# Four-layer selective scan and expert FFN on one core: delta on GpSimd, three and a half products with B there, a new order inside a step, another order of the loads and of the last scatters

**Trace summary.** How to read it: one execution, slowest core, us unless ns; L and a number is a source line. 1 busy time by engine, 2 the same in 40 slices (tenths; PEclk the granted TensorE clock), 3 DMA queues, 4 the chain that set the end, 5 groups by cost and what they waited for, 6 DMA issues and landing times. The chain is left out here.

```text
span 3858.7 us, 37088 instructions
## 1 busy us (share of the span) xinstructions
PE 3295.1 (85%) x8972; PEld 1454.8 (38%) x8972; DVE 3455.8 (90%) x2525; ACT 2333.2 (60%) x3512; POOL 3369.3 (87%) x1563
## 2 busy tenths in 40 slices
PE   2889989899898988999889998999988999886276
PEld 1333333333333333333333333333333333334276
DVE  0999999999999999999999999999999999998145
ACT  1666666666666666666666666666666666662044
POOL 0999999999999999999999999999999999995457
PEclk9999999999999999999999999999999999997588
DMA  7333333333333333333333333333333333332111
GB/s 192 94 94 103 102 103 102 93 104 106 105 102 93 102 103 103 103 93 107 105 103 102 91 103 103 102 104 93 103 102 100 102 94 99 103 100 71 33 53 54
DMA packets 223507, 378.24 MB, mean 98 GB/s; under 512 B 25222, under 2 KB 52233, under 8 KB 222896
## 3 DMA queue, kind: packets, MB, share of 16 engines
q1 hardware_dynamic: 218928, 367.25, 33.0%
q0 software_dynamic: 4352, 8.47, 0.7%
HBM read 358.17 MB, written 17.97 MB: 97 GB/s over the span
## 5 line engine op out<-in xcount | busy, mean ns | idle before, releaser
L1065 POOL TENSOR_TENSOR ch<-h_state,c_bcast 128x1024 f32<-128x1024 f32 x1024 | 2462.5, 2422 | 237.3 <-DVE h_state L879 234.4
L879 DVE TENSOR_TENSOR_SCAN h_state<-ps_decays,dbu 128x1024 f32<-128x1024 f32 x1024 | 2317.3, 2278 | 76.3 <-ACT ps_decays L720 76.3
L487 PE MATMUL ps_sum<-ch,ident_sb 128*128 128x512 f32 x4096 | 1920.3, 596 | 21.2 <-DVE gated L851 20.6
L720 ACT ACTIVATE ps_decays<-delta,a_sb 128x510 f32<-128x510 f32 x2048 | 1322.2, 679 | 934.7 <-DVE h_state L879 932.5
L487 PEld LDWEIGHTS ps_sum<-ch,ident_sb 128*128 128x128 f32 x4096 | 763.1, 190 | 848.7 <-issue 816.8
L868 DVE TENSOR_TENSOR dbu<-du,ps 128x1024 f32<-128x1024 f32 x768 | 922.3, 1201 | 31.5 <-PE ps L479 31.5
L1075 POOL TENSOR_TENSOR dbu<-du,b_bcast 128x1024 f32<-128x1024 f32 x256 | 602.8, 2355 | 0.1
L479 PE MATMUL ps<-bc_parts,sel_sb 96*128 96x512 bf16 x768 | 296.0, 385 | 274.7 <-DVE dbu L868 273.6
L416 PE MATMUL ps<-layer_in,w_tap_sb 128*128 128x512 f32 (+3 forms) x1024 | 483.4, 595 | 3.0 <-ACT sp_relu L702 1.4
L416 PEld LDWEIGHTS ps<-layer_in,w_tap_sb 128*128 128x128 f32 x1024 | 195.8, 191 | 251.0 <-issue 249.2
L479 PEld LDWEIGHTS ps<-bc_parts,sel_sb 96*128 96x128 bf16 x768 | 74.1, 97 | 568.6 <-DVE dbu L868 402.0
(11 more groups left out here) (115 smaller groups left out, 2047.4 us busy)
## 6 DMA issues: line engine op xcount, KB each, us to landing
c_bcast<-bc_hbm SPq DMA_DIRECT2D x1024, 256.0 KB, 3.3
b_bcast<-bc_hbm SPq DMA_DIRECT2D x256, 256.0 KB, 4.0
sorted_x<-zero_rows SPq DMA_DIRECT2D x1, 4680.0 KB, 44.6
c_bcast<-sorted_x SPq DMA_DIRECT2D x18, 260.0 KB, 2.8
x_stage<-in_x SPq DMA_DIRECT2D x16, 256.0 KB, 4.1
bc_hbm<-dt_rows SPq DMA_DIRECT2D x64, 64.0 KB, 3.1
h_state<-in_conv_w SPq DMA_DIRECT2D x1, 2048.0 KB, 8.4
h_state<-in_w SPq DMA_DIRECT2D x1, 2048.0 KB, 8.6
```

The source lines that it names most:

```text
L487: last = pe.matmul(ps_y[h], ident_sb[:, :], ch[:, n % RING, h, :], start=(n == 0), stop=(n == D_STATE - 1))
L720: act.activation(ps_decays[:, n % 2, h * T:(h + 1) * T].rearrange("p (s t) -> p s t", s=SPT)[:, :, 1:SEQ], delta[:, k % 2, h, :].rearrange ...
L879: dve.tensor_tensor_scan(h_state[:, n % RING, :], ps_decays[:, n % 2, :], dbu[:, n % RING, :], 0.0, ALU.mult, ALU.add).then_inc(scanned, 1)
L1065: pool.tensor_tensor(ch[:, n % RING], h_state[:, n % RING, :].rearrange("p (h t) -> p h t", h=HALVES), c_bcast[:, n % C_RING, :].unsqueeze ...
```

**Old kernel.**

| | before |
|---|---|
| median of 3 runs | 3862.51 us |
| profiled execution, its own time | 3860.51 us |
| span of the profile | 3858.7 us |
| mean granted TensorE clock | 0.971 |
| VectorE busy | 3455.8 us (90%) |
| GpSimd busy | 3369.3 us (87%) |
| TensorE busy | 3295.1 us (85%) |
| ScalarE busy | 2333.2 us (60%) |
| moved by DMA | 378.24 MB, 98 GB/s |

**Task.**

```python
def _mamba_layer(x, wi, cw, cb, wx, wdt, bdt, Alog, Dp, wo):    # D_INNER 256, D_STATE 16
    u, z = jnp.split(jnp.einsum('bld,ed->ble', x, wi), 2, axis=-1)
    u = _silu(_causal_conv(u, cw, cb))                          # 4 taps
    x_dbl = jnp.einsum('bld,ed->ble', u, wx)                    # dt (64), Bm (16), Cm (16)
    delta = softplus(jnp.einsum('blr,dr->bld', dt, wdt) + bdt)
    dA  = jnp.exp(jnp.einsum('bld,dn->bldn', delta, -jnp.exp(Alog)))
    dBu = jnp.einsum('bld,bln->bldn', delta * u, Bm)
    # h = dA_t * h + dBu_t ;  y_t = sum_n h[n] * C_t[n]
    return jnp.einsum('bld,ed->ble', (ys + u * Dp) * _silu(z), wo)

for i in range(4):
    h = _mamba_layer(h, ...)
x = _layernorm(x + h)
route = sigmoid(x @ Wr + br)                                    # best of 8 experts, y * max_prob
x = _layernorm(x + out)
```

**Patch.** It forms delta on GpSimd. GpSimd's states are 2, 4, 8 and 12 where they were 2, 6, 9 and 12, and of state 2 it forms only the second half; VectorE forms the first. The places of the preparatory work among the 16 states move, and z's second half goes from PSUM through Silu with no copy. The loads are issued in another order; TensorE starts with tile 0 alone; the residual is loaded tile by tile and the padding zeroed in nine parts during the steps. The scatter of the last but one group is split around the last group's norm.

```diff
-AT_U0 = (14, 15)
+AT_U0 = (13, 15)
-AT_SILU = 4
-AT_X, AT_HIGH = 6, 6
+AT_SILU = 3
+AT_X, AT_HIGH = 5, 6
-AT_REST, AT_MID, AT_REST2, AT_LOW = 7, 8, 8, 9
-AT_DELTA, AT_PARTS = 9, 10
-AT_EXP, AT_LN = 11, 12
-AT_SUM, AT_DU = 12, 12
+AT_REST, AT_MID, AT_REST2, AT_LOW = 6, 6, 7, 7
+AT_DELTA, AT_PARTS = (7, 9), 9
+AT_EXP, AT_LN = 10, 10
+AT_SUM, AT_DU = 9, 11
-ON_POOL = (2, 6, 9, 12)
-SKIP_AT = 4
-ON_DVE = tuple(n for n in range(D_STATE) if n not in ON_POOL)
-POOL_AHEAD = 3
+ON_POOL = (2, 4, 8, 12)
+SHARED = 2
+SKIP_AT = 10
+ON_DVE = tuple(n for n in range(D_STATE) if n not in ON_POOL or n == SHARED)
+POOL_AHEAD = 4
+ZERO_PARTS, ZERO_FROM = 9, 9
+RESIDUAL_PER_STEP = 2
...
 # sync
+            sp.dma_start(x_stage[:, 0], x_t[0]).then_inc(x_loaded[0], 16)
+            for dst, src in ((ident_sb[:, :], ident), (w_u_sb[:, 0:1], w_u[:, 0:1]), (conv_place(0, 1), conv_rows(0, 1)),
+                             (chan_sb[:, :, :, :], chan)):
+                sp.dma_start(dst, src).then_inc(w_first, 16)
+            # the ten others count on w_loaded; then x_t[1] and b_r
-            sp.dma_start(residual[:, :, 0:D_MODEL], x.rearrange("s (b p) d -> p (s b) d", p=P)).then_inc(residual_loaded, 16)
-            sp.dma_start(sorted_x.ap().rearrange("(b p) d -> p b d", p=P),
-                         zero_rows[:, :].unsqueeze(1).to_broadcast([P, sorted_blocks, ROW])).then_inc(pad_zeroed, 16)
...
+                for t in range((s - 1) * RESIDUAL_PER_STEP, s * RESIDUAL_PER_STEP):
+                    if 0 <= t < tiles:
+                        load_residual(t)
+                if ZERO_FROM <= s < ZERO_FROM + ZERO_PARTS:
+                    zero_part(s - ZERO_FROM)
...
 # tensor, start
-            pe.wait_ge(w_loaded, 16 * WEIGHT_DMAS)
-            for p in range(STREAMS - 1):
-                project_in(p, p)
+            pe.wait_ge(w_first, 16 * FIRST_DMAS)
+            project_in(0, 0)
             pe.wait_ge(taps_ready, D_CONV)
             pe.wait_ge(skip_made, 1)
             for h in range(HALVES):
                 project_u(0, 0, h)
                 finish_u(0, 0, h)
+            pe.wait_ge(w_loaded, 16 * WEIGHT_DMAS)
...
             for h in range(HALVES):
                 project_delta(0, 0, h)
+            for p in range(1, STREAMS - 1):
+                project_in(p, p)
...
 # scalar
+                act.wait_ge(z_mm, 2 * p + 2)
+                act.activation(z_gate[:, k % 2, 1, :], ps_j[:, :], ACT.Silu).then_inc(z_taken, 1)
+                act.wait_ge(z_taken, 2 * p + 1)
+                act.activation(z_gate[:, k % 2, 0, :], z_raw[:, :], ACT.Silu).then_inc(z_ready, 1)
...
 # vector
-                dve.tensor_tensor(dbu[:, n % RING, :].rearrange("p (h t) -> p h t", h=HALVES), du[:, k % 2],
-                                  ps_b[:, :].unsqueeze(1).to_broadcast([P, HALVES, T]), ALU.mult).then_inc(dbu_ready, 1)
+                mine = 1 if n == SHARED else HALVES
+                dve.tensor_tensor(dbu[:, n % RING, 0:mine * T].rearrange("p (h t) -> p h t", h=mine), du[:, k % 2, 0:mine],
+                                  ps_b[:, :].unsqueeze(1).to_broadcast([P, mine, T]), ALU.mult).then_inc(dbu_ready, 1)
...
-                    if n == AT_SUM and not is_last(s):
-                        make_delta(s + 1, k + 1)
...
+            dve.wait_ge(w_first, 16 * FIRST_DMAS)
+            # the taps of layer 0
             dve.wait_ge(w_loaded, 16 * WEIGHT_DMAS)
+            # the taps of layers 1 to 3, then skip_sb as before (skip_made)
...
 # gpsimd
+            def make_delta(p, k):
+                pool.wait_ge(sp_ln, p + 1)
+                pool.tensor_tensor(delta[:, k % 2], sp_relu[:, :, :], sp_exp[:, :, :], ALU.add).then_inc(delta_ready, 1)
...
+                first = 1 if n == SHARED else 0
+                # dbu of state n, halves first to 1
...
+                    if n == AT_SUM and not is_last(s):
+                        make_delta(s + 1, k + 1)
                     if n == AT_DU and not is_last(s):
                         make_du(s + 1, k + 1)
...
-            for g in range(groups - BEHIND, groups):
-                scatter_out(g)
+            scatter_out(groups - 3)
+            scatter_out(groups - 2, range(2))
+            rstd2(groups - 1)
+            scatter_out(groups - 2, range(2, GROUP))
+            scatter_out(groups - 1)
```

More of the change, by code:

```diff
@@ L160, in layer_stack_moe @@
         ps_t, hid_banks = quarters[0:2], quarters[2:4]
-        z_raw, conv = sp_exp, sp_relu
+        z_raw, conv = sp_exp[:, 0, :], sp_relu
         w_u_sb = ch[:, 0].rearrange("p h t -> p (h t)").rearrange("p (l e) -> p l e", l=LAYERS)
@@ L215, in layer_stack_moe @@
         expert_of = sb("expert_of", [P, sorted_blocks], I32)
-        names = ["w_loaded", "bias_loaded", "x_loaded0", "x_loaded1", "zeroed", "a_neg", "a_ready",
+        names = ["w_first", "w_loaded", "bias_loaded", "x_loaded0", "x_loaded1", "zeroed", "a_neg", "a_ready",
                  "in_mm", "out_mm", "u_mm", "z_mm", "x_mm", "delta_mm",
@@ L229, in layer_stack_moe @@
                  "x2_ready", "stats2", "mv2", "var2_s", "pow2_s", "rstd2_s", "o_ready"]
-        (w_loaded, bias_loaded, x_loaded0, x_loaded1, zeroed, a_neg, a_ready,
+        (w_first, w_loaded, bias_loaded, x_loaded0, x_loaded1, zeroed, a_neg, a_ready,
          in_mm, out_mm, u_mm, z_mm, x_mm, delta_mm,
@@ L248, in layer_stack_moe @@
         out_scattered = [sem(f"out_scattered{i}") for i in range(GROUP_BUFS)]
-        WEIGHT_DMAS = 12
+        FIRST_DMAS, WEIGHT_DMAS = 4, 10
         MAX_FOUND = 3
@@ L296, in _ @@
         def _(sp):
[L297 to L301, removed]
+            taps_of_layer = D_CONV * D_INNER
@@ new lines, in conv_rows, with conv_place @@
+            def conv_rows(lo, hi):
+                return conv_w.rearrange("(a f) -> a f", a=1)[:, lo * taps_of_layer:hi * taps_of_layer].to_broadcast(
+                    [P, (hi - lo) * taps_of_layer])
+            def conv_place(lo, hi):
+                return conv_w_sb[:, lo:hi].rearrange("p l c e -> p (l c e)")
+            sp.dma_start(x_stage[:, 0], x_t[0]).then_inc(x_loaded[0], 16)
+            for dst, src in ((ident_sb[:, :], ident), (w_u_sb[:, 0:1], w_u[:, 0:1]), (conv_place(0, 1), conv_rows(0, 1)),
+                             (chan_sb[:, :, :, :], chan)):
+                sp.dma_start(dst, src).then_inc(w_first, 16)
@@ L302, in _ @@
+            for dst, src in ((w_z_sb[:, :, :], w_z), (w_x_sb[:, :, :, :], w_x), (minus_sb[:, :], minus),
+                             (w_delta_sb[DT_ROWS, :, :], w_delta), (a_sb[:, :], a_log), (sel_sb[:, :, :], sel),
+                             (w_u_sb[:, 1:LAYERS], w_u[:, 1:LAYERS]), (conv_place(1, LAYERS), conv_rows(1, LAYERS)),
                              (w_out_sb[:, :, :, :], w_out), (w_r_sb[:, :], w_r)):
                 sp.dma_start(dst, src).then_inc(w_loaded, 16)
-            for t in range(2):
-                sp.dma_start(x_stage[:, t], x_t[t]).then_inc(x_loaded[t], 16)
+            sp.dma_start(x_stage[:, 1], x_t[1]).then_inc(x_loaded[1], 16)
@@ L306, in _ @@
             sp.dma_start(b_r_sb[:, :], b_r.rearrange("(a e) -> a e", a=1).to_broadcast([P, EXPERTS])).then_inc(bias_loaded, 16)
-            sp.dma_start(residual[:, :, 0:D_MODEL], x.rearrange("s (b p) d -> p (s b) d", p=P)).then_inc(residual_loaded, 16)
             sp.wait_ge(zeroed, 1)
-            sp.dma_start(sorted_x.ap().rearrange("(b p) d -> p b d", p=P),
-                         zero_rows[:, :].unsqueeze(1).to_broadcast([P, sorted_blocks, ROW])).then_inc(pad_zeroed, 16)
+            zero_blocks = sorted_blocks // ZERO_PARTS
@@ L313, in store_c, with load_residual, zero_part @@
+            def load_residual(t):
+                sp.dma_start(residual[:, t * BLK:(t + 1) * BLK, 0:D_MODEL], x_t[t]).then_inc(residual_loaded, 16)
+            def zero_part(i):
+                sp.dma_start(sorted_x.ap()[i * zero_blocks * P:(i + 1) * zero_blocks * P].rearrange("(b p) d -> p b d", p=P),
+                             zero_rows[:, :].unsqueeze(1).to_broadcast([P, zero_blocks, ROW])).then_inc(pad_zeroed, 16)
             def store_c(p, k):
@@ L344, in step @@
                     load_x(tile_of(q, q) + 2, q)
+                for t in range((s - 1) * RESIDUAL_PER_STEP, s * RESIDUAL_PER_STEP):
[3 more added lines that the diff above has]
+                    zero_part(s - ZERO_FROM)
+            load_x(2, 0)
             sp.wait_ge(w_loaded, 16 * WEIGHT_DMAS)
-            for t in range(2, STREAMS + 1):
-                load_x(t, t - 2)
             store_c(0, 0)
@@ L353, in _ @@
                 load_c(0, 0, n)
+            for t in range(3, STREAMS + 1):
+                load_x(t, t - 2)
             for s in range(steps):
@@ L382, in project_in @@
                     wait(pe, in_ready, p)
+                    if p > 0:
+                        pe.wait_ge(sp_abs, 4)
                 else:
@@ L424, in project_u @@
                 if h == 0:
```

(77 more changed lines are left out.)

**Outcome.** Faster: a run takes 5.9% less time than it did.

The kernel after takes 3635.67 us, the median of 4 runs (3634.28 to 3636.47), against 3862.98 us before on the same chip: a ratio of 0.9412, with a 95% interval of 0.9396 to 0.9428. That is 227 us less, where 85 were forecast.

The account below looks back on a forecast made before the run. VectorE was taken to bound the steps, with GpSimd nearly level after the change. From 3862.5 us, 50 for the steps and 34 for the start were taken off, 0 for the scatters: 3778 us, range 3748 to 3812.

Parts of the forecast that it names:

- The start: Before the steps: u on TensorE starts near 25 us in place of 61, some 2 us given back, 34 us less.
- The end: After the steps: the scatters keep their number, so the change there was counted as 0.
- That VectorE bounds the steps: In the steps: VectorE is the limit, busy 963 of 1000 us, against GpSimd's 931 and TensorE's 906.
- The step that failed: In the steps: VectorE's waits for decays (1.2 us a step) and for B stay about as they are.
- new waits between two full engines: In the 64 steps: of 58 us less, only 50 were counted, to allow for these waits.
- GpSimd was sized: In the steps: GpSimd busy 50.9 us a step, its waits for scans shrinking from 3.7 to about 1.5 us.
- The rival that the forecast named: In each step GpSimd stands for Ln before delta: 54.6 us a step, 3911 us in all; slower was given 0.04.
- GpSimd's 3.7 us of waits for scans: In each step: these waits shrink to about 1.5 us; in the rival they are kept.
- Moving delta: In each step VectorE loses 1.36 us of addition and 0.3 of wait, gains about 0.6: about 1.0 us less.

**Why the forecast of 3778 us was wrong: the steps' waits went away.**

The measured time is 3635.67 us, 227 us under the kernel before. The forecast had 85 us: 34 at the start, 50 in the 64 steps, none at the end.

**The start was right.** The forecast was that tile 0 no longer waits behind the residual's load and the zeroing, that u starts near 25 us in place of 61, and that some 2 us are given back. TensorE starts u at 25.28 us, and VectorE's first product comes at 64.4 us in place of 98.9: 34.5 us, so 1.6 were given back.

**The end was right.** The order of the last scatters was counted as 0. From the last scan to the end both kernels take 339.5 us.

**That VectorE bounds the steps was right,** and so was the share of its work that moved. The addition leaves VectorE and half a product comes, which took 0.66 us (0.57 from start to start). The forecast left VectorE with about 50.6 us of work a step (51.4 less 1.36, plus 0.6), and a step now takes 50.44.

**The step that failed** is this one: "VectorE's waits for decays (1.2 us a step) and for B should stay about as they are", and the 8 us counted on top for new waits between two full engines. The diff moved nearly every place of the preparatory chain (Silu, the projection x, the split of B and C, delta's projection and the softplus of the next step), and no term was worked out for it. Before, VectorE idled 20.1 us for decays, 7.4 for B and 5.3 for Ln in 900 us, about 1.9 us of each step; after, 1.0 us in 900. Each wait also costs about 0.1 us more, as back-to-back operations overlap (two scans in a row take 4.46 us, one 2.28) and those behind a wait do not. The forecast counted only Ln's 0.3 of the 1.9 as going. The other 1.6, some 0.4 of overlap and the 8 us make about 135 of the 142 us that it missed in the steps.

**GpSimd was sized 1.0 us too high.** The forecast had it busy 50.9 us a step with 1.5 of waits left, and so a step of 52.4. It is busy 989 of 1000 us, 49.9 a step, about what it was before, and waits 0.5 for Ln. Before, one of its products in each step ran beside VectorE's addition and took 3.37 us; now none takes more than 2.40, so the move gave back 1.0 of the 2.3 us that it cost.

**The main cause of the measured gain is the new order inside a step.** With the new order and loads, but delta still added on VectorE, the kernel took 3706.46 us, 0.9585 of before; 120 us of that trace's gain lie in the steps, 1.88 us each, and VectorE waited for no decay, not for Ln, and 0.7 us in 900 for B. With delta moved to GpSimd and all else old, the kernel took 3830.97 us, 0.9907 of before: 36 us, with the 20.1 us of waits for decays untouched, the 7.4 for B gone and a new wait of 1.1 us a step for du. The other way round, with ScalarE's and TensorE's chain put back to its old states the kernel after took 3749.92 us, and with only skip and u's first taps put back 3743.20, each over 100 us more. Together they are more than the 120 us of the order, so the places do not add up. The likely reason, argued from the traces and not tried by itself, is that TensorE and ScalarE hand the chain back and forth in fixed order, and a part that comes late holds up the decays and the B's behind it: VectorE waited 13.0 us for decays and 14.3 for B in 900 in the first of the two runs, 4.7 and 19.1 in the second.

**Why the decays waited:** two Silus and two table loads form a block that occupies ScalarE for 4.6 us (4.7 after), and the decays of a later state stand behind it. At state 4 VectorE has 6.6 us of work from the scan that frees the decays' buffer up to scan 7, while ScalarE needs one pair of decays, the block and another pair, 7.3 us: scan 7 waits 0.69. At state 3 the gate lies in that stretch as well, 8.8 us of work against 7.8, and the block is hidden. With the chain back at its old states the wait at scan 7 came back, 0.72 us. Which states GpSimd takes is not the reason: with its old ones (2, 6, 9, 12) the kernel after took 3636.94 us.

**The rival that the forecast named,** GpSimd standing still each step for Ln, with 54.6 us a step and 3911 us, did not come: GpSimd waits for Ln 9.1 us in 18 steps, 0.5 each. Exp stands one state earlier and Ln two; no run put back only these. A longer wait would not have cost a step either: with skip and u's first taps put back GpSimd waited for Ln 26.0 us in 900, and VectorE never waited for GpSimd. When GpSimd's 3.7 us of waits for scans had to be given up, they could be: they were there because VectorE was late, and went when it wasn't. After, they are 0.7 us in 900.

**Moving delta** was counted as 1.0 us a step: 1.36 for the addition and 0.3 for its wait, less 0.6. It was worth 0.56 with the old order, where the wait for du took 1.1 back while B's 0.4 went, and 1.12 with the new one, where the addition on VectorE takes 1.88 us by the way it falls against GpSimd's products. From start to start the 3.0 us of a step are 1.29 for the addition, less 0.57 for the half product, 1.9 of waits and some 0.4 that are left, which fits the five waits of a step at about 0.1 of lost overlap each.

What stays open: how the 1.88 us a step of the order divide among its places, since they interact and were put back in two lots only. That z's second half is no longer copied was not put back in any run; the order's share holds it.

**What to carry to other kernels.**

When a diff moves places in several in-order instruction streams, don't carry the old waits over: for each block that delays a neighbour, compare what must run before, in and after it with the work that the bounding engine has in that stretch (here 7.3 against 6.6 us, and with the block one state earlier 7.8 against 8.8). Waits of the bounding engine that recur each step (1.9 of 53.4 us, 64 times) can be worth more than the operation that a change moves. Such places belong together: one of them moved alone, the Silu block put back from state 3 to 4, turned a gain of 5.9% into a loss of 0.7%.

**What the runs showed of the hardware.**

**An addition on VectorE with both inputs in SBUF and GpSimd's products hold each other up.** Alone, at the start of the kernel before, the addition takes 1.23 us:

```profile
94.74 1.23 DVE L839 TENSOR_TENSOR delta<-sp_relu,sp_exp 128x1024 f32<-128x1024 f32 x1 [70.96 <-ACT sp_exp L710]
```

With the new order and delta on VectorE it starts at 2013.78, amid a product of GpSimd, and takes 1.89:

```profile
2013.78 1.89 DVE L870 TENSOR_TENSOR delta<-sp_relu,sp_exp 128x1024 f32<-128x1024 f32 x1
```

```profile
2012.23 2.36 POOL L1101 TENSOR_TENSOR ch<-h_state,c_bcast 128x1024 f32<-128x1024 f32 x1
```

GpSimd's product ends at 2014.6. From there to the end of the addition at 2015.67 are 1.1 us, nearly its whole length alone. The product behind it on GpSimd starts at 2014.5 and takes 3.35 us, not 2.36, so that the two together take 5.66:

```profile
2012.23 5.66 POOL L1101 TENSOR_TENSOR ch<-h_state,c_bcast 128x1024 f32<-128x1024 f32 x2
```

This is as if each waited for the other to finish. In the kernel before, the addition starts at 2012.68 and the next product of GpSimd at 2012.89, and that one takes 3.37:

```profile
2012.89 3.37 POOL L1065 TENSOR_TENSOR ch<-h_state,c_bcast 128x1024 f32<-128x1024 f32 x1
```

The kernel after, without such an addition on VectorE, has no product by C above 2.40 us in 286. So, set against the kernel before, GpSimd paid 2.32 us a step for delta and got 1.0 back. The Trainium skill, page "SBUF — State Buffer", section "Who interferes with whom", says that a VectorE instruction with two SBUF inputs contends with a GpSimd instruction that reads SBUF, and that the order of issue decides which of the two is blocked; the traces agree, with 0.65 us lost on one side and 1.0 on the other. VectorE's other operations in the steps have at most one input in SBUF beside one in PSUM, and beside them GpSimd's products keep their 2.36 us.

**TensorE's clock fell behind an idle stretch of 2.4 us.** With Silu one state later TensorE stood 2.39 us in each step, and the stretch behind it, 2051.5 to 2055.1 us, has a granted clock of 0.53, the lower level of 1.2 GHz for nearly all of it; four matmuls took 3.63 us and not 1.88. Of the kernel with Silu one state later, around the stretch, TensorE only (busy us, granted clock, DMA share, GB/s):

```profile
2045.00:2051.50 6.50, 4.08 (x10) 1.00 0.45 119
2051.50:2055.10 3.60, 3.60 (x5) 0.53 0.31 73
2055.10:2062.00 6.90, 6.14 (x17) 1.00 0.32 73
```

The idle 2.39 us and the 1.75 us of slower matmuls bring the B behind them 4.1 us late. In the kernel after that B is ready 1.0 us before VectorE takes it (2006.7 and 2007.69 us), and the 3.1 us that remain are VectorE's waits up to that product, 0.72 for decays and 2.43 for B. With 0.26 and 0.44 at the next operations and about 0.1 of lost overlap behind each wait, that is the 4.1 us a step which the shift of one state cost.
